# An eight-core transformer layer: head stacks built by TensorE from 32-row quadrants, values projected inside the loop, the relative mask on ScalarE

**Profiler page.** How to read it: one execution, slowest core, us unless ns; L and a number is a source line. 1 busy time by engine, 2 the same in 40 slices (tenths; PEclk the granted TensorE clock), 3 DMA queues, 4 the chain that set the end, 5 groups by cost and what they waited for, 6 DMA issues and landing times.

```text
span 147.5 us, 6505 instructions; the slowest of 8 cores (145.0 to 147.5 us)
## 1 busy us (share of the span) xinstructions
PE 127.8 (87%) x2967; PEld 109.9 (74%) x2967; DVE 120.8 (82%) x202; ACT 94.5 (64%) x127; POOL 21.9 (15%) x39
## 2 busy tenths in 40 slices
PE   0099977855999999997999999999999998997873
PEld 0079742543888989985998998999998886996563
DVE  5594769989867999999729999999999999942831
ACT  3039562892697799988916949949798557840040
POOL 8452174500000000000000000120000061000220
PEclk9999999999999999999779999999999999999999
DMA  5794098893640360045000000000000000000001
GB/s 106 158 249 125 2 263 212 238 279 81 119 99 4 76 136 12 4 99 114 9 4 4 4 4 0 4 7 4 4 18 4 4 4 4 10 17 0 4 0 36
DMA packets 17146, 9.32 MB, mean 63 GB/s; under 512 B 10840, under 2 KB 16608, under 8 KB 16992
## 3 DMA queue, kind: packets, MB, share of 16 engines
q1 hardware_dynamic: 17120, 8.92, 24.9%
HBM read 6.29 MB, written 2.64 MB: 61 GB/s over the span
## 4 chain that ended last, share of the span: by engine, by line
PE 67%; DVE 19%; issue 6%; ACT 3%; DMA 2%; POOL 1%; DVEq 0%; ACTq 0%; POOLq 0%
PE ps_s L424 12%; PE ps_s L417 9%; PE ps_x L466 6%; PE ps_x L487 6%; PE ps_x L446 5%; PE ps_x L438 4%; DVE k L956 4%; PE ps_s L552 3%; DVE q L956 3%; PE ps_s L429 3%; PE ps_x L561 2%; PE ps_s L466 2%; DMA weights<-x 2%; PE ps_x L539 2%; ACT weights L737 2%
## 5 line engine op out<-in xcount | busy, mean ns | idle before, releaser
L1012 DVE TENSOR_TENSOR weights<-weights,mb 128x2048 f32<-128x2048 f32 (+1 forms) x17 | 36.9, 2172 | 0.0
L737 ACT COPY weights<-ps_s 128x1024 f32<-128x1024 f32 x32 | 31.8, 1020 | 5.9 <-PE ps_s L424 5.1
L745 ACT ACTIVATE weights<-weights 128x2048 f32<-128x2048 f32 (+1 forms) x17 | 30.7, 1815 | 2.5 <-DVE weights L1012 2.3
L424 PE MATMUL ps_s<-qq,tr 128*128 128x32 bf16 x640 | 26.4, 194 | 1.0 <-issue 1.0
L417 PE MATMUL ps_s<-qh,k 128*128 128x64 bf16 x512 | 25.5, 193 | 0.4 <-ACT weights L737 0.4
L417 PEld LDWEIGHTS ps_s<-qh,k 128*128 128x128 bf16 x512 | 20.8, 98 | 3.6 <-ACT weights L737 1.2
L424 PEld LDWEIGHTS ps_s<-qq,tr 128*128 128x128 bf16 x640 | 22.4, 100 | 1.1 <-issue 1.1
L987 DVE TENSOR_TENSOR mtmp<-weights 128x1024 f32<-128x1024 f32 x15 | 18.3, 1218 | 2.2 <-ACT weights L737 2.1
L1266 POOL TENSOR_TENSOR rstd<-var,minus_half 128x1 f32<-128x1 f32 x4 | 2.2, 557 | 101.4 <-DVE var L1036 101.4
L751 ACT COPY mb<-ps_x 128x512 f32<-128x512 f32 x16 | 9.4, 590 | 11.0 <-PE ps_x L446 10.9
L1002 DVE TENSOR_REDUCE top<-ps_x 128x4 f32<-128x512 f32 x16 | 10.9, 682 | 4.0 <-PE ps_x L438 3.7
(11 more groups left out here) (135 smaller groups left out, 195.3 us busy)
## 6 DMA issues: line engine op xcount, KB each, us to landing
stack_q<-weights SPq DMA_DIRECT2D x6, 288.0 KB, 3.8
tv<-relv_ext SPq DMA_DIRECT2D x1, 1536.0 KB, 8.7
qq<-stack_q SPq DMA_DIRECT2D x6, 256.0 KB, 5.1
qh<-stack_q SPq DMA_DIRECT2D x6, 128.0 KB, 4.4
stack_q<-weights SPq DMA_DIRECT2D x3, 192.0 KB, 4.7
w_sb<-w SPq DMA_DIRECT2D x2, 256.0 KB, 4.5
weights<-stk SPq DMA_DIRECT2D x1, 512.0 KB, 7.0
cst_sb<-cst SPq DMA_DIRECT2D x1, 352.0 KB, 3.5
```

What stands on the lines that cost most here:

```text
L424: mm = pe.matmul(cols[:, :, q:q + 2], tr[:, j0:j0 + P], qq[:, g % 2, :, UQ * j + q:UQ * j + q + 2], start=False, stop=(q == UQ - 2), skip_ ...
L737: act.copy(dst, src).then_inc(evacuated, 1)
L745: act.activation(v, v, ACT.Exp, scale=SCALE).then_inc(exped, 1)
L1012: dve.tensor_tensor(v, v, m, ALU.subtract).then_inc(shifted, 1)
```

**Starting point.**

- median of 3 runs: 148.52 us (147.2 to 156.54)
- the profiled execution: 149.33 us, span 147.5 us on the slowest core
- spans of the cores: 145.0 to 147.5 us
- TensorE busy: 127.8 us (87%)
- VectorE busy: 120.8 us (82%)
- ScalarE busy: 94.5 us (64%)
- GpSimd busy: 21.9 us (15%)
- chain that ended last: TensorE 67%, VectorE 19%, issue 6%, ScalarE 3%, DMA 2%

**Task.**

```python
x = x + 0.5 * ffn(layernorm(x))        # relu, 128 -> 512 -> 128
q, k, v = proj(Wq, bq), proj(Wk, bk), proj(Wv, bv)   # of layernorm(x)
idx = clip(r[None, :] - r[:, None], -128, 128) + 128
scores = (einsum('bhqd,bhkd->bhqk', q, k)
          + einsum('bhqd,qkd->bhqk', q, rel_k[idx])) / sqrt(8)
w = softmax(scores)
out = einsum('bhqk,bhkd->bhqd', w, v) + einsum('bhqk,qkd->bhqd', w, rel_v[idx])
x = x + out @ Wo.T + bo
x = x + 0.5 * ffn(layernorm(x))
```

**Patch.** The copies to 32-row places go. TensorE multiplies the 32 rows of a quadrant, as they lie in the parts, by 0/1 matrices of 32 rows, and adds the three parts in PSUM; the matrices come from DRAM as bf16. Only the first half of the queries is projected in the preamble; the second half, and the values (projected twice, once for each layout), are projected after the scores of unit 0. The bias of the values goes through Wo into the bias of the output. Queries of groups 1 to 3 go through DRAM in two blocks. The mask is eight ScalarE operations with a 0 or 1 of each row as the scale, in place of two of VectorE. The rest of the loop's lists is put in a new order (left out here).

```diff
-    i, head, hp, pair = p // 32, (p % 32) // HD, r // HALF, np.array(PAIRS)[r % NP]
+    head, hp, pair = p % 32 // HD, r // HALF, np.array(PAIRS)[r % NP]
     same_d = p % HD == (r % HALF) // NP
-    mats = [same_d & (head == 2 * al + hp) & (pair[:, :, operand] == i) for operand in (1, 0) for al in range(2)]
-    mats += [same_d & (head == beta) & (pair[:, :, 0] == i) for beta in range(4)]
-    return np.ascontiguousarray(np.concatenate(mats, axis=1).astype(np.float32))
+    mats = [same_d & (head == 2 * al + hp) & (pair[:, :, 1] == i) for al in range(2) for i in range(PARTS)]
+    mats += [same_d & (head == beta) & (pair[:, :, 0] == i) for beta in range(4) for i in range(PARTS)]
+    one = np.where(np.concatenate(mats, axis=1), 0x3F80, 0).astype(np.uint16)
+    return np.ascontiguousarray(one).view(np.float32)
...
+        LATER = [slice(P, 2 * P), slice(2 * P, S)]
+        N_STORED = 16 * 3 * PARTS
+        def cast_queries(copy, share, of_heads):
+            rows = slice(HALF * share, HALF * share + HALF)
+            src = ps_x[rows].rearrange("r (h q) -> r h q", h=H)
+            if of_heads:
+                return copy(qh[rows, 0].rearrange("r (a hp) q -> r hp a q", hp=2)[:, share],
+                            src.rearrange("r (a hp) q -> r hp a q", hp=2)[:, share])
+            return copy(qq[rows, 0].rearrange("r h (q two) -> r two h q", two=2)[:, share],
+                        src.rearrange("r h (q two) -> r two h q", two=2)[:, share])
+        K_SHARE = [4, 6]
+        def cast_keys(copy, share, hf):
+            pairs = (slice(0, K_SHARE[hf]), slice(K_SHARE[hf], H // 2))[share]
+            bank = (ps_s, ps_x)[hf].rearrange("p (a s) -> p a s", s=HALF_S)
+            return copy(k2[:, pairs, HALF_S * hf:HALF_S * (hf + 1)], bank[:, pairs])
...
-            def stack(n):
-                if n in BEFORE:
-                    pe.wait_ge(stack_act, BEFORE[n] + 1)
-                    at_least(pe, stack_dve, BEFORE[n] + 1 - Q_ROUNDS)
-                mats, width = stack_round(n)
-                for k, (mat, parts) in enumerate(mats):
-                    mm = pe.matmul(BANK_PAIRS[n][:, width * k:width * (k + 1)], stk_bf[0:PARTS * 32, mat, :], parts,
-                                   start=True, stop=True)
-                mm.then_inc(stacked, 1)
+            def stack_queries(i):
+                pe.wait_ge(q_part[i], 1)
+                for beta in range(4):
+                    for b in range(4):
+                        mm = pe.matmul(ps_x[:, 512 * b + P * beta:512 * b + P * beta + P],
+                                       stk_bf[32 * b:32 * b + 32, SEL_R + PARTS * beta + i, :], qp[32 * b:32 * b + 32, i, 0:P],
+                                       start=(i == 0 and beta == 0), stop=(i == PARTS - 1 and beta == 3), skip_group_check=True)
+                if i == PARTS - 1:
+                    mm.then_inc(q_stacked, 1)
+            def stack_keys(hf):
+                for i in range(PARTS):
+                    pe.wait_ge(k_part[i], hf + 1)
+                    for al in range(2):
+                        for b in range(4):
+                            mm = pe.matmul((ps_s, ps_x)[hf][:, 512 * b + HALF_S * al:512 * b + HALF_S * (al + 1)],
+                                           stk_bf[32 * b:32 * b + 32, SEL_K + PARTS * al + i, :],
+                                           kp[32 * b:32 * b + 32, i, HALF_S * hf:HALF_S * (hf + 1)],
+                                           start=(i == 0 and al == 0), stop=(i == PARTS - 1 and al == 1), skip_group_check=True)
+                mm.then_inc(k_stacked, 1)
+            def project_later_queries():
+                pe.matmul(ps_r[:, 0:HALF_S], wq_sb[:], xnT[1][:, HALF_S:S], start=True, stop=True)
+                pe.wait_ge(late_loaded, 16 * N_LATE)
+                pe.matmul(ps_r[:, HALF_S:HALF_S + P], bv_sb[:].to_broadcast([P, P]), wo_sb[:],
+                          start=True, stop=True).then_inc(later_q_done, 1)
+            def project_values():
+                for n in range(2):
+                    for c in range(NC):
+                        mm = pe.matmul(ps_x[:, 512 * (2 + n) + P * c:512 * (2 + n) + P * c + P], xnT[1][:, P * c:P * c + P],
+                                       wv_sb[:], start=True, stop=True)
+                    mm.then_inc(v_done, 1)
...
-                k_first = [(0, wk_sb, k_done), (1, wq_sb, q_done)]
-                for n, wt, done in (k_first[::-1], k_first)[hf]:
-                    pe.matmul(ps_s[:, S * (2 * hf + n):S * (2 * hf + n) + HALF_S], wt[:],
-                              xnT[1][:, HALF_S * hf:HALF_S * (hf + 1)], start=True, stop=True).then_inc(done, 1)
-            pe.wait_ge(stk_cast, 1)
+                if hf == 0:
+                    pe.matmul(ps_s[:, S:S + HALF_S], wq_sb[:], xnT[1][:, 0:HALF_S], start=True, stop=True).then_inc(q_done, 1)
+                pe.matmul(ps_s[:, S * (2 + hf):S * (2 + hf) + HALF_S], wk_sb[:],
+                          xnT[1][:, HALF_S * hf:HALF_S * (hf + 1)], start=True, stop=True).then_inc(k_done, 1)
+            pe.wait_ge(stk_loaded, 16)
             pe.wait_ge(x1_made, 2)
-            warm(WARM_SPLIT, ps_x[:, 3 * 512:4 * 512])
-            pe.wait_ge(q_spread[0], 4 * PARTS)
-            for n in range(Q_ROUNDS):
-                stack(n)
+            for i in range(PARTS):
+                stack_queries(i)
+            pe.wait_ge(q_left, 1)
             pe.wait_ge(k_left, 2)
-            warm(WARM_STACK, ps_s[:, 2 * S:3 * S])
-            pe.wait_ge(k_spread[0], 4 * PARTS)
-            for n in range(Q_ROUNDS, Q_ROUNDS + 2):
-                stack(n)
-            pe.wait_ge(q_left, 2)
-            for c in range(NC):
-                mm = pe.matmul(ps_s[:, 3 * S + P * c:3 * S + P * c + P], xnT[1][:, P * c:P * c + P], wv_sb[:],
-                               start=True, stop=True)
-            mm.then_inc(v_done, 1)
-            warm(WARM_VALUES, ps_s[:, 2 * S:3 * S])
-            pe.wait_ge(k_spread[1], 4 * PARTS)
-            for n in range(Q_ROUNDS + 2, ROUNDS):
-                stack(n)
+            warm(WARM_SPLIT, ps_s[:, 0:S])
+            stack_keys(0)
+            pe.wait_ge(q_cast_act, 2)
+            pe.wait_ge(q_cast_dve, 2)
+            stack_keys(1)
             pe.wait_ge(tr_step, TR_STEPS)
-            pe.wait_ge(stack_act, ROUNDS - 2)
-            pe.wait_ge(stack_dve, ROUNDS - 2 - Q_ROUNDS)
+            pe.wait_ge(k_cast_act, 1)
+            pe.wait_ge(k_cast_dve, 1)
             scores(0, (0, 1))
-            pe.wait_ge(stack_act, ROUNDS)
-            pe.wait_ge(stack_dve, ROUNDS - Q_ROUNDS)
-            pe.wait_ge(v_made, 1)
+            pe.wait_ge(k_cast_act, 2)
+            pe.wait_ge(k_cast_dve, 2)
             scores(0, (2, 3))
+            project_later_queries()
+            project_values()
...
+            def mask(G):
+                act.wait_ge(rel_done, UPG * (G + 1))
+                at_least(act, o_done, G)
+                for parity in range(2):
+                    for q in range(QUAD):
+                        own_cols = rown[:].rearrange("p h (o j q) -> p h o j q", j=2, q=QUAD)[:, :, :, parity, q]
+                        ins = act.activation(own_cols, ps_r.rearrange("p (o h q) -> p h o q", h=H, q=QUAD)[:, :, :, q],
+                                             ACT.Copy, scale=own[:, parity, q:q + 1])
+                    ins.then_inc(masked, 1)
...
+            def later_queries():
+                act.wait_ge(later_q_done, 1)
+                act.activation(q_rest[:, HALF_S:S], ps_r[:, 0:HALF_S], ACT.Identity, bias=bq_sb[:, 0:1]).then_inc(later_q, 1)
+                act.copy(bias_row[:], ps_r[:, HALF_S:HALF_S + P]).then_inc(bias_row_made, 1)
+                act.wait_ge(later_q, 1)
+                act.copy(qp[:, 0, HALF_S:S], q_rest[:, HALF_S:S]).then_inc(q_part[0], 1)
+            def near_values():
+                act.wait_ge(seats_set, 1)
+                act.wait_ge(v_done, 1)
+                for dst, src in lay_values(0):
+                    act.copy(dst, src).then_inc(v_laid[0], 1)
+            def later_middle():
+                act.wait_ge(later_q_left, 1)
+                act.copy(qp[:, 1, HALF_S:S], q_rest[:, HALF_S:S]).then_inc(q_part[1], 1)
...
             act.wait_ge(qkv_loaded, 16 * len(qkv_loads))
             copy_half(1, 0)
-            upper_part(0, 1)
-            upper_part(0, 0)
+            upper_queries()
+            upper_keys(0)
             copy_half(1, 1)
-            middle_part(0, 1)
-            middle_part(0, 0)
-            upper_part(1, 0)
-            upper_part(1, 1)
-            middle_part(1, 0)
-            middle_part(1, 1)
+            middle_queries()
+            middle_keys(0)
+            upper_keys(1)
             act.wait_ge(zeroed, ZEROED)
-            for n in range(ROUNDS):
-                act.wait_ge(stacked, n + 1)
-                if n < Q_ROUNDS:
-                    act.copy(*stack_out(n, 0))
-                    act.copy(*stack_out(n, 1)).then_inc(stack_act, 1)
```

(265 more changed lines are left out.)

315 lines of the change are left out of this document (155 added, 160 removed).

**Estimate beforehand.** VectorE's copies set the order before the first score, and TensorE the pace in most of the loop; -8 - 1.5 + 2.5 + 0.5 = -6.5, with a margin -7.5 us, gave 141.0 us, 8 times in 10 between 136.5 and 146.0.

**Outcome.** The kernel now needs 2.2% more time.

The changed kernel took 151.47 us, the median of 4 runs (150.23 to 156.83), beside 147.92 us of the kernel before on the same chip. The ratio is 1.0223, with a 95% interval of 1.0128 to 1.0318: slower by about 3.3 us and clear of the noise, though whether by more than 2% is not settled; 141.0 us was forecast.

A forecast was written before the change was run, and what follows sets the result against it.

The forecast's parts named there:

- The order: In the loop, the new order of the engines' lists: a margin that took the forecast from -6.5 to -7.5 us.
- The mask: Eight mask operations leave VectorE in the loop, 5.4 us, counted as 1.5 gained; the last mask on ScalarE costs about 0.5.
- The new start: Before the first score, VectorE's copies go: first score near 28.5 us, 8 us earlier.
- given back by queries and values projected inside the loop: Values twice, later queries among the scores, ScalarE's copies between first evacuations: together about 2.5 us lost.
- the query parts: On the way to the first score: ready 2.5 us after the query projection starts.
- the 48 matmuls: On the way to the first score: 48 small matmuls and the query casts take about 5 us.
- the keys: On the way to the first score: key stacking and its cast take 2 us.
- The sum: Whole kernel: -8 - 1.5 + 2.5 + 0.5 = -6.5 us, with the margin -7.5 us.
- The rival of the forecast: 32-row matmuls lower the clock, ScalarE starts score banks late all loop: about 150 us; slower by over 2% given 0.06.

**Why the prediction was wrong.**

**The main cause.** The change puts every engine's list in a new order, and there VectorE's subtraction of unit 10 (a unit is 32 queries, a group four units) stands behind the maxima of units 13, 14 and 15. ScalarE's copy of unit 12's maximum needs that subtraction, because it writes the buffer that the subtraction reads, and TensorE's next step, the transposition (`turn`) of unit 13's maxima, needs the copy. On the slowest core TensorE waited 3.3 us there, at 105 to 108.5 us, with the second half of group 1's multiplication by the values behind it in its list, its weights ready since about 88 us. Moving that one subtraction up, and nothing else, took the kernel from 151.47 to 145.98 us (ratio to the kernel before 0.9877 instead of 1.0223). Putting the ready multiplication ahead of the wait instead gave back 2.4 us (ratio 1.006).

The Trainium skill's page "PSUM — Partial Sum Buffer", section "Engine vs sequencer instructions", says that ScalarE's, VectorE's and GpSimd's queues are strictly first in, first out, and that matmuls start and complete in program order. The trace agrees: ready values stood 3.3 us behind the turn.

**The order: the step that failed.** The forecast did not price the new order; it took it as 1 us gained, "a margin for the loop's new order", without a reason. From 146.76 us (the changed kernel with the engines' lists of the kernel before from the first scores on) to 151.47 us it cost 3.65%, or 5.4 us. It sits in the second half: with the lists of the kernel before from unit 8 on, the kernel took 146.79 us. With the mask on VectorE in both, the new order cost 5.5%, about 8 us by the ratios (143.29 to 150.6 us). The lists of the changed kernel show the place: the subtraction of unit 10 stands behind maxima of unit 15, and the copy of unit 12's maximum waits for the subtraction of two units before.

**The mask: wrong in sign.** The forecast was 1.5 us gained in the loop, because eight operations of 0.68 us leave VectorE, and 0.5 us lost at the end. With the lists of the kernel before, moving the mask to ScalarE took the kernel from 143.29 to 146.76 us: 3.3 us lost by the ratios. A mask holds VectorE for 1.29 us and ScalarE for 2.3. The third one stood ahead of ScalarE's last copy of a maximum, the fourth ahead of TensorE's last `select`, and that step came 2.1 us later on the slowest core. The rest lies behind the last computation, on half of the cores, and its cause is open. That time freed on VectorE is worth little because TensorE sets the pace is a reading; no run shows it alone. In the new lists the place of the mask was worth less than can be told: 150.6 us with the mask on VectorE and 151.47 without.

**The new start: right in mechanism, and its sum partly by luck.** The forecast was the first score 8 us earlier and about 2.5 us given back by queries and values projected inside the loop, 5.5 us in all. With the lists and VectorE's mask of the kernel before behind the new start the kernel took 143.29 us, ratio 0.9633, or 5.4 us less than before. But the first score came 8.8 us earlier, so 3.4 us were given back, 0.7 of them outside the spans of the cores: two misses of 0.8 and 0.9 us cancel. On the way to the first score the query parts took 3.1 us instead of 2.5, the 48 matmuls (0.85 us together) with the query casts 3.1 instead of 5, and the keys 2.5 instead of 2.

**The sum.** Measured were -5.4 for the start, +3.3 for the mask and +5.4 for the order, +3.3 us in all. As differences along one row of kernels they must add up; with the order changed first, the order would have about 8 us and the mask almost nothing. Forecast were -5.5, -1.0 and -1.0.

**The rival of the forecast: the clock fell, but not for its reason.** The forecast named as the way to a slower kernel (150 us) that the 32-row matmuls let the clock fall, and that ScalarE, copying the scores out, frees their banks late through the whole loop. The second did not happen: on the slowest core TensorE's work on the scores waited 0.3 us in all for these copies, 1.2 before the change. The granted clock of the start was full in both kernels (1.00 from 18.8 to 30 us after the change), so the 32-row matmuls did not do it. Nor did the value matmuls before the change, as the forecast had read a clock of 0.83 between 70 and 80 us: TensorE had worked 1.05 of the 2 us from 68 us, the clock was 0.54 from 72 to 74 us, 64 value matmuls took 3.41 us there, and the next 64, at 78.09 us and full clock, took 1.95.

In the changed kernel the clock fell late in the loop, after TensorE had waited: on one core 0.16 us of work in 3 us, then 0.50 for 3 us. From 95 to 115 us the mean granted clock was 0.83 to 0.91 on seven of eight cores, and 1.00 on all eight with the subtraction moved up. On those cores this is part of why one moved line gained more than its wait: on one of them the transposition of unit 13's maxima came 2.85 us earlier and the step behind the values 4.36 us earlier, and 1.29 of these 1.51 us are the same matmuls at full clock (0.66 us for 1.09, 1.08 for 1.94).

The slowest core of the profile is not one of them: its clock stayed at 1.00 through and behind the same wait. It had lost its time before. At 66.3 us TensorE stood idle for 1.47 us, for which the profile shows no cause, the clock was 0.50 from 70 to 72 us, and at the turn of unit 12 this core was 2.8 us behind core 1 (100.29 against 97.52 us). So not all of the 5.1 us is shown to be the moved line's doing: with it the mean of the eight spans fell by 3.7 us, and the longest by 4.8.

**What to carry to other kernels.**

When a change rewrites the order of several in-order lists, price the order itself: for each operation that others wait for, read what now stands ahead of it on its own engine and what ready work stands behind the wait on the waiting engine. Here the lists let early stages run ahead (scores and maxima of units 13 to 15) while the buffer behind the chain was freed later, and one line cost 5.1 us. Before moving work from a busy engine to an idler one, read what stands behind it in the idler one's list: here VectorE was busy for 82% and ScalarE for 64%, and the move lost 3.3 us.

**What the runs showed of the hardware that was not expected.**

- Matmuls of 32 rows in four quadrants ran side by side: 24 with 256 columns took 0.83 us together, or 35 ns each, while in the kernel before 8 of 96 rows and the same width took 1.05 us (line 403, from 31.23 us), 131 ns each. The Trainium skill's page "TensorEngine Tiling (Array Packing)", section "Theoretical Speedup", gives up to four times for a small dimension of 32 or less. The traces agree for one matmul: the ratio is 3.8. The same selection of keys takes three times as many of the small ones, so the whole step gained only 0.2 us.
- On seven of eight cores a wait of TensorE, 0.16 us of work in 3 us on one of them, was followed by a clock of 0.50, so that a late subtraction was paid for twice. On the eighth a wait of the same length (0.19 us of work in 3 us) was followed by a clock of 1.00.
- With the new start, the lists of the kernel before and the mask on ScalarE, four cores had an instruction queue that moved 24 packets instead of 23, and there the span ended 3.6 to 3.9 us after VectorE's last operation instead of 2.2 to 2.3. In the changed kernel two cores with 24 packets ended 2.2 to 2.3 us after it, so the packet alone does not do it.
- VectorE's maximum of two chunks took 2.25 us when an addition on GpSimd had started 0.14 us ahead of it, and 1.22 us alone, in the changed kernel's timeline, core 0:

```profile
42.48 1.30 POOL L1317 TENSOR_TENSOR x<-x,bo_sb 128x512 f32<-128x512 f32 x1
42.62 2.25 DVE L1049 TENSOR_TENSOR mtmp<-weights 128x1024 f32<-128x1024 f32 x1
...
45.62 1.22 DVE L1049 TENSOR_TENSOR mtmp<-weights 128x1024 f32<-128x1024 f32 x1
```

The Trainium skill's page "SBUF — State Buffer", section "SBUF: two separate sides", says that VectorE and GpSimd share one pair of ports as an exclusive lock, taken by an operation of VectorE with two SBUF inputs when GpSimd's reads SBUF, and that the one that comes second fully blocks. The trace agrees: the maximum is longer by 1.03 us, and 1.16 us of the addition were left when it started.
